# Dense diffusion: the bias laid into PSUM and h copied out by ScalarE, and every third chunk's reaction added on VectorE

## The chip, the cores and the metric

The kernel runs on one core of a Trainium2 chip. The metric is the device time in microseconds of one execution. Before the change it is 8789.54 us, the median of three runs (8778.61 to 8794.08).

## What is computed

The reference passes node features x (100000 x 64) through four graph layers, each on the normalised x and each added back to it. The change lies in the dense half of the first layer, where every node, without its edges, needs

```python
h = jnp.maximum(_layernorm(x, axis=-1), 0.0)
...
h = x @ W.T + b
...
norm = deg_inv_sqrt[row] * deg_inv_sqrt[col]
agg = jax.ops.segment_sum(norm[:, None] * h[col], row, num_segments=n)
diffusion = ALPHA * (agg - h)
reaction = BETA * jax.nn.relu(h)
return h + diffusion + reaction
```

with ALPHA = 0.05 and BETA = 1.5, and then x + the result. The dense stage writes two things for each node: h times its inverse root degree (to be gathered along the edges later), and the base 0.95 h + x + 1.5 relu(h), divided by 0.05 times the inverse root degree, so that the edge sums can be added to it and scaled once.

## The kernel before, in words

The stage is `diffusion_dense` (L703). It cuts the nodes into 49 chunks (STEPS) of 128 partitions x 16 nodes x 64 features, so a chunk is a tile of 128 x 1024 floats, 512 KB. Five engines work on it, each with its own queue, executed in order. `pipeline` (L68) writes each queue: for round c it walks the list `order` and issues each stage with delay d for chunk c - d; the middle rounds run in a loop unrolled six times (slots=DEEP). Engines meet through semaphores: `wait_ge` holds a queue until a count is reached, `once_past` waits for the chunk some rounds back, `held` is a wait on GpSimd. All engines meet at the end of the stage.

Of one chunk b:

- SyncE loads x (L738) once x_free says that its buffer, one of six, is free.
- VectorE `centre` (L698 to L700, in `mean_off`) takes the mean off. ScalarE `norm` (L782) squares, VectorE `variance` (L754) sums the squares, ScalarE `root` (L787) takes the square root, VectorE `scale` (L759, L760) divides. The small sums and inverses lie in PSUM.
- TensorE `turn` transposes (L683, eight), ScalarE `turn` copies this out with a relu (L792, into hT), and TensorE multiplies by the weights (L691, sixteen) into one of two buffers psH.
- VectorE `close` adds the bias row out of psH into h0 (L767), and then blends 0.95 h0 + x into hi (L769).
- ScalarE `positive` makes 1.5 relu(h0) in rl (L797).
- GpSimd `mix` makes lo = h0 times the inverse root degree (L831), adds rl to hi (L837) and scales hi (L839). Behind L831 it also gives x_free (L833) and `scaled`.
- ScalarE stores lo twice and hi once (L802 to L804) and gives o_free when the three have landed; an output buffer is reused after six chunks.

The order by hand of VectorE's round c is scale(c-2), variance(c-1), close(c-3), centre(c) (L773); that of ScalarE is norm(c-1), root(c-1), turn(c-2), positive(c-3), store(c-5), landed(c-6) (L810); TensorE has one stage, GpSimd one.

Of the kernel before, what the change touches and what calls it, by code (L numbers as in the profile page):

```python
# [21 lines left out]
P = 128  # L22
D = 64
# [144 lines left out]
def held(eng, sem, value, passed):  # L168


    eng.wait_ge(sem, value)
    eng.sem_inc(passed, 1)  # L172
# [18 lines left out]
def grouped(ap, width):  # L191
    return ap.rearrange("p (g f) -> p g f", f=width)
# [510 lines left out]
def diffusion_dense(nc, g, a):  # L703
# [3 lines left out]
    with Room(nc, g, "dd") as r:  # L707
# [8 lines left out]
        stored = [r.sem(f"stored{k}") for k in range(DEEP)]  # L716
        last_in = r.sem("last_in")
        grow = r.sb("grow", [P, COLS])
        x_free, o_free, link_s, squared, centred, summed, rooted, normed, turned, evac, product, h_made, mixed, relued, scaled, ready, cleared, lo_made, blended = (r.sem(n) for n in (
            "x_free", "o_free", "link", "squared", "centred", "summed", "rooted", "normed", "turned", "evac", "product", "h_made", "mixed", "relued", "scaled", "ready", "cleared", "lo_made", "blended"))  # L720
        with nc.Block() as block:
            @block.sync
            def _(sp):
                sp.sem_inc(x_free, DEEP)
                view = a["x"]

                def load(b):
                    sp.wait_ge(x_free, b.number + 1)
                    if isinstance(b.number, int) and b.number == STEPS - 1:
                        sp.dma_start(x[b.slot][:, LAST_FULL * D:W], g.zeros[:, LAST_FULL * D:W]).then_inc(cleared, 16)  # L730
                        sp.wait_ge(cleared, 16)
                        sp.dma_start(grouped(x[b.slot][:, 0:LAST_FULL * D], D),
                                     view[CHUNK * (STEPS - 1):N - LAST_REST, :].rearrange("(j p) d -> p j d", p=P)).then_inc(last_in, 16)
                        sp.dma_start(x[b.slot][0:LAST_REST, LAST_FULL * D:(LAST_FULL + 1) * D], view[N - LAST_REST:N, :]).then_inc(x_in[b.slot], 16)
                        sp.wait_ge(last_in, 16)
                    else:
                        whole = view[0:(STEPS - 1) * CHUNK, :].rearrange("(c j p) d -> c p j d", p=P, j=J)
                        sp.dma_start(grouped(x[b.slot][:, :], D), whole[b.number]).then_inc(x_in[b.slot], 16)  # L738
                pipeline(sp, load, slots=DEEP)

            @block.vector
            def _(dve):
                link = Link(dve, link_s)

                def centre(b):
                    s = b.slot
                    link.restart()
                    dve.wait_ge(x_in[s], 16 * b.nth)
                    mean_off(nc, link, x[s][:, :], cen[s][:, :], sums[:, s, :], J).then_inc(centred, 1)

                def variance(b):
                    s = b.slot
                    dve.wait_ge(squared, b.number + 1)
                    nc.vector.tensor_reduce(sd[:, s, :], grouped(sq[s % 2][:, :], D), AXX, ALU.add).then_inc(summed, 1)  # L754

                def scale(b):
                    s = b.slot
                    dve.wait_ge(rooted, b.number + 1)
                    link(nc.vector.reciprocal(inverse[:, s, :], sd[:, s, :]))  # L759
                    nc.vector.tensor_tensor(grouped(cen[s][:, :], D), grouped(cen[s][:, :], D), spread(inverse[:, s, :], D), ALU.mult).then_inc(normed, 1)  # L760

                def close(b):
                    s = b.slot
                    dve.wait_ge(product, b.number + 1)
                    dve.wait_ge(scaled, b.number + 1)
                    dve.wait_ge(o_free, b.number + 1)
                    nc.vector.tensor_tensor(grouped(h0[s % 2][:, :], D), grouped(psH[s % 2][:, :], D), each_group(g.w["b0"][:, :], J), ALU.add).then_inc(h_made, 1)  # L767
                    dve.wait_ge(h_made, b.number + 1)
                    nc.vector.scalar_tensor_tensor(hi[s][:, :], h0[s % 2][:, :], 0.95, x[s][:, :], ALU.mult, ALU.add).then_inc(blended, 1)  # L769

                link(nc.vector.reciprocal(grow[:, :], g.dis[:, :]))
                link(nc.vector.tensor_scalar(grow[:, :], grow[:, :], 20.0, None, ALU.mult))
                pipeline(dve, order=[(2, scale), (1, variance), (3, close), (0, centre)], slots=DEEP)  # L773

            @block.scalar
            def _(act):
                def norm(b):
                    s = b.slot
                    act.wait_ge(centred, b.number + 1)
                    if not (isinstance(b.number, int) and b.number < 2):  # L780
                        act.wait_ge(summed, b.number - 1)
                    nc.scalar.activation(sq[s % 2][:, :], cen[s][:, :], ACT.Square).then_inc(squared, 1)  # L782

                def root(b):
                    s = b.slot
                    act.wait_ge(summed, b.number + 1)
                    nc.scalar.activation(sd[:, s, :], sd[:, s, :], ACT.Sqrt, bias=g.eps[:, :], scale=1.0 / D).then_inc(rooted, 1)  # L787

                def turn(b):
                    s = b.slot  # L790
                    act.wait_ge(turned, b.number + 1)
                    nc.scalar.activation(hT[s % 2][:, :], psT[:, :], ACT.Relu).then_inc(evac, 1)  # L792

                def positive(b):
                    act.wait_ge(h_made, b.number + 1)
                    once_past(act, mixed, b, 2)
                    nc.scalar.activation(rl[b.slot % 2][:, :], h0[b.slot % 2][:, :], ACT.Relu, scale=1.5).then_inc(relued, 1)  # L797

                def store(b):
                    s = b.slot  # L800
                    act.wait_ge(ready, b.number + 1)
                    act.dma_start(chunk_of(g.t0, b.number), lo[s][:, :]).then_inc(stored[s], 16)  # L802
                    act.dma_start(chunk_of(g.acc0[0], b.number), lo[s][:, :]).then_inc(stored[s], 16)
                    act.dma_start(chunk_of(g.acc0[1], b.number), hi[s][:, :]).then_inc(stored[s], 16)  # L804

                def landed(b):
                    act.wait_ge(stored[b.slot], 48 * b.nth)
                    act.sem_inc(o_free, 1)
                act.sem_inc(o_free, DEEP)
                pipeline(act, order=[(1, norm), (1, root), (2, turn), (3, positive), (5, store), (6, landed)], slots=DEEP)  # L810

            @block.tensor
            def _(pe):
                def turn(b):
                    s = b.slot
                    pe.wait_ge(normed, b.number + 1)
                    transpose_pairs(nc, psT, cen[s], g.ident, J // 2).then_inc(turned, 1)
                    pe.wait_ge(evac, b.number + 1)
                    once_past(pe, h_made, b, 2)
                    times(nc, psH[s % 2], hT[s % 2], g.w["w0"], J // 2).then_inc(product, 1)  # L820
                pipeline(pe, order=[(0, turn), (2, nothing)], slots=DEEP)

            @block.gpsimd
            def _(pool):
                pool.sem_inc(scaled, 2)

                def mix(b):
                    s = b.slot
                    at = bass.ds(b.number * J, J)
                    held(pool, h_made, b.number + 1, g.passed)  # L830
                    nc.gpsimd.tensor_tensor(grouped(lo[s][:, :], D), grouped(h0[s % 2][:, :], D), spread(g.dis[:, at], D), ALU.mult).then_inc(lo_made, 1)  # L831
                    held(pool, blended, b.number + 1, g.passed)
                    pool.sem_inc(x_free, 1)  # L833
                    held(pool, relued, b.number + 1, g.passed)
                    held(pool, lo_made, b.number + 1, g.passed)
                    pool.sem_inc(scaled, 1)
                    nc.gpsimd.tensor_tensor(hi[s][:, :], hi[s][:, :], rl[s % 2][:, :], ALU.add).then_inc(mixed, 1)  # L837
                    held(pool, mixed, b.number + 1, g.passed)
                    nc.gpsimd.tensor_tensor(grouped(hi[s][:, :], D), grouped(hi[s][:, :], D), spread(grow[:, at], D), ALU.mult).then_inc(ready, 1)  # L839
                pipeline(pool, mix, slots=DEEP)  # L840

# [1233 lines left out]
```

## Time and profile before

| | before |
|---|---|
| median of three runs | 8789.54 us |
| the profiled execution, device time | 8797.8 us |
| its span, first to last instruction | 8796.0 us |
| VectorE busy in the span | 4568.8 us (52%) |
| GpSimd busy | 3860.5 us (44%) |
| ScalarE busy | 1608.1 us (18%) |
| TensorE busy | 4764.7 us (54%) |

The shares are means over a dozen stages with different limits and say little of one stage. Dense diffusion lies at about 313 to 714 us of the span; stretches, timelines and groups of instructions below are of that part. In a timeline each line is an instruction (or several alike, xN) with its start, its length, its output and inputs; a bracket at its end gives the idle time of the engine just ahead of it and what ended that. In the names buffer numbers are left out: dd_h is h0, dd_t is lo, dd_base is hi.

### The profile page before, as it was taken

How to read it: one execution, taken by the hardware profiler on the slowest of the kernel's cores; microseconds unless marked ns; L12 is line 12 of the kernel's file. 1: busy time of each engine (PE TensorE's matmuls, PEld its weight loads, DVE VectorE, ACT ScalarE, POOL GpSimd, SP SyncE). 2: the span in 40 equal slices, each digit the busy share in tenths (PEclk: the TensorE clock that was granted, in tenths of full speed). 3: DMA queues.
4: the chain of work that ended last, by engine and by line, in shares of the span. 5: the costliest groups of instructions: out<-in, count | busy, mean ns of one | idle time of the engine just before them, and what ended most of it. 6: DMA issues, size and time to landing. Idle time of an engine off the chain costs nothing. (4 is left out here: it accounts for less than half of the span.)

```text
span 8796.0 us, 101433 instructions
## 1 busy us (share of the span) xinstructions
PE 4764.7 (54%) x31645; PEld 4225.7 (48%) x31722; DVE 4568.8 (52%) x5769; ACT 1608.1 (18%) x2242; POOL 3860.5 (44%) x3348
## 2 busy tenths in 40 slices
PE   4663357307678444454673545556876116811497
PEld 2453346206678344444673545555876005710375
DVE  6995432456678465556861222227887006800257
ACT  0241123103334111112340000002433000000001
POOL 0496657317740466665015555550001771067305
PEclk9766689758889776666896677678998558955699
DMA  4496667782227322222462222224787001120008
GB/s 182 130 275 175 142 139 142 232 310 62 62 90 245 102 69 65 69 69 66 159 224 62 81 81 79 80 78 141 251 306 284 15 14 36 47 76 12 6 1 234
DMA packets 852130, 1076.51 MB, mean 122 GB/s; under 512 B 590703, under 2 KB 603396, under 8 KB 850636
## 3 DMA queue, kind: packets, MB, share of 16 engines
q1 hardware_dynamic: 548972, 794.54, 27.9%
q0 software_dynamic: 144256, 90.12, 6.8%
q10 hardware_dynamic: 158560, 187.31, 6.4%
q8 instruction: 212, 3.47, 0.2%
q14 instruction: 130, 1.06, 0.0%
HBM read 633.88 MB, written 444.06 MB: 123 GB/s over the span
## 5 line engine op out<-in xcount | busy, mean ns | idle before, releaser
L847 POOL DMA_INDIRECT gc_msgs<-t,src_rows x784 | 782.9, 999 | 1527.8 <-POOLq L147 850.0
L1923 PE MATMUL gc_ring<-gc_msgs,gc_hot 128*128 x4736 | 676.2, 287 | 813.1 <-issue 794.5
L1923 PEld LDWEIGHTS gc_ring<-gc_msgs,gc_hot 128*128 128x128 f32 x4736 | 625.9, 201 | 821.5 <-issue 815.4
L847 POOL DMA_INDIRECT at2s_ends<-h,src_rows x392 | 372.0, 949 | 923.3 <-POOLq L147 445.7
L901 POOL DMA_INDIRECT acc<-de_sums,de_put x392 | 607.2, 1549 | 324.8 <-issue 159.5
L1949 DVE TENSOR_TENSOR gcn_acc<-gcn_acc,gc_ring 128x512 f32 x148 | 101.7, 687 | 1180.9 <-remote 853.6
L847 POOL DMA_INDIRECT at1s_ends<-x,src_rows x392 | 411.7, 1050 | 672.9 <-POOLq L147 383.6
L847 POOL DMA_INDIRECT re_rows<-x,src_rows x392 | 450.7, 1150 | 161.1 <-issue 123.5
L1035 PE MATMUL de_ring<-de_win,de_pick 128*128 x2368 | 343.5, 305 | 277.4 <-DMA de_win<-t 277.4
L1035 PEld LDWEIGHTS de_ring<-de_win,de_pick 128*128 128x128 f32 x2368 | 323.5, 217 | 299.8 <-issue 293.8
L847 POOL DMA_INDIRECT at1s_ends<-x,dst_rows x392 | 396.0, 1010 | 119.5 <-issue 118.9
L1403 PE MATMUL re_psR<-w_rel,re_own 128*128 128x128 f32 x3136 | 411.4, 294 | 42.9 <-issue 41.2
L1403 PEld LDWEIGHTS re_psR<-w_rel,re_own 128*128 128x128 f32 x3136 | 400.9, 210 | 50.6 <-issue 50.6
L847 POOL DMA_INDIRECT at2s_ends<-h,dst_rows x392 | 369.9, 944 | 119.5 <-issue 119.5
L691 PE MATMUL at2s_psY<-w_skip_a,at2s_xT 128*128 128x128 f32 x784 | 179.1, 401 | 396.1 <-DVE at2s_out L1609 394.5
L2022 ACT ACTIVATE gf_uT<-gf_psT 128x512 f32<-128x512 f32 x49 | 29.3, 597 | 1990.3 <-PE gf_psT L683 1990.3
L1938 DVE TENSOR_TENSOR gc_hot<-gc_fixed,steep 128x2048 f32<-128x2048 f32 x148 | 337.8, 2283 | 64.5 <-DMA gcn_acc<-t 32.3
L691 PEld LDWEIGHTS at2s_psY<-w_skip_a,at2s_xT 128*128 128x128 f32 x784 | 156.5, 297 | 417.4 <-DVE at2s_out L1609 414.2
L1340 DVE SCALAR_TENSOR_TENSOR re_own<-re_types,re_relation,re_hT 128x1024 f32<-128x1024 f32 x196 | 246.5, 1282 | 186.9 <-remote 115.2
L683 PE MATMUL at1s_psX<-ident,at1s_xd 128*128 128x128 f32 x392 | 98.2, 379 | 402.9 <-ACT at1s_xT L1558 291.5
L1205 PE MATMUL at1w_ps<-at1w_local,at1w_hot 128*128 (+1 forms) x2368 | 283.4, 278 | 55.8 <-issue 22.7
L1205 PE MATMUL at2w_ps<-at2w_local,at2w_hot 128*128 (+1 forms) x2368 | 283.2, 278 | 56.2 <-issue 22.1
(472 smaller groups left out, 11899.1 us busy)
## 6 DMA issues: line engine op xcount, KB each, us to landing
rew_win<-x SPq DMA_DIRECT2D x74, 544.0 KB, 4.0
at1w_win<-g SPq DMA_DIRECT2D x74, 544.0 KB, 4.0
at2w_win<-g SPq DMA_DIRECT2D x74, 544.0 KB, 4.0
de_near<-same SPq DMA_DIRECT2D x74, 512.0 KB
de_win<-t SPq DMA_DIRECT2D x74, 512.0 KB
x<-rew_win SPq DMA_DIRECT2D x74, 512.0 KB, 2.9
h<-at1w_win SPq DMA_DIRECT2D x74, 512.0 KB, 2.9
h<-at2w_win SPq DMA_DIRECT2D x74, 512.0 KB, 2.9
```

The costliest lines, as they stand in the source:

```text
L683: last = nc.tensor.transpose(to[:, k * P:(k + 1) * P], src[:, k * P:(k + 1) * P], ident[:, :])
L691: last = nc.tensor.matmul(to[:, k * wide:(k + 1) * wide], left[:, k * P:(k + 1) * P], weight[:, :], start=start, stop=stop, skip_group_che ...
L847: nc.gpsimd.indirect_dma_start(buf[:, t * width:(t + 1) * width], None, table, bass.IndirectOffsetOnAxis(ap=rows[:, t:t + 1], axis=0)).the ...
L901: nc.gpsimd.indirect_dma_start(g.acc0[j % SUMS], bass.IndirectOffsetOnAxis(ap=put[:, j:j + 1], axis=0), sums[:, j * D:(j + 1) * D], None, ...
L1035: done = nc.tensor.matmul(ring[:, bass.ds(both[n], 2 * D)], pick[u % 2][:, n, :], win[k][:, bass.ds(both[HALF + n], 2 * D)], start=False, ...
L1205: done = nc.tensor.matmul(ps[k][:, (S - 1 - n) * SLOT:S * SLOT][:, bass.ds(at[n], SLOT)], hot[k][:, n, :], local[k][:, bass.ds(at[n], SLOT ...
L1340: nc.vector.scalar_tensor_tensor(own[q][:, :], types[s][:, :], relation[:, q:q + 1], hT[s][:, :], ALU.is_equal, ALU.mult).then_inc(masked[ ...
L1403: last = nc.tensor.matmul(psR[s][:, t * P:(t + 1) * P], own[q][:, t * P:(t + 1) * P], each_group(g.w["rel"][:, q * D:(q + 1) * D], 2), sta ...
L1923: done = nc.tensor.matmul(ring[:, bass.ds(to[n], SLOT)], hot[k][:, n, :], each_group(msgs[:, bass.ds(of[n], MID)], SLOT // MID), start=Fal ...
L1938: nc.vector.tensor_tensor(hot[m % 2][:, :, :], each_group(fixed[:, 0:P], S), spread(g.steep[:, m * S:(m + 1) * S], P), ALU.is_equal).then_ ...
L1949: nc.vector.tensor_tensor(grouped(window, MID), grouped(window, MID), slots[(m - 1) % 2][:, :, 0:MID], ALU.add).then_inc(added, 1)
L2022: nc.scalar.activation(uT[b.slot % 2][:, :], psT[b.slot % 2][:, :], ACT.Copy).then_inc(evac, 1)
```

## The change

Before the matrix product, ScalarE writes the bias row, repeated over the groups, into psH (`preload`); TensorE accumulates onto it (start=False), after four products with zeros that open the four PSUM banks once. ScalarE then copies h out of psH into h0 and makes the relu out of psH too (`positive`). VectorE's close waits for that copy (h_made) and only blends; in the chunks of slot 0 and 3, every third one, it also adds rl to hi, in place of GpSimd (`on_dve`). GpSimd waits for o_free itself, since VectorE's wait no longer stands ahead of h.

```diff
@@ -716,8 +716,15 @@
         stored = [r.sem(f"stored{k}") for k in range(DEEP)]
         last_in = r.sem("last_in")
         grow = r.sb("grow", [P, COLS])
...
+
+        def on_dve(b):
+            return b.slot % 3 == 0
+
+        def pool_sums(b):
+            return (b.nth - 1) * (DEEP - DEEP // 3) + sum(k % 3 != 0 for k in range(b.slot + 1))
+
...
         with nc.Block() as block:
             @block.sync
             def _(sp):
@@ -761,12 +768,14 @@
 
                 def close(b):
                     s = b.slot
-                    dve.wait_ge(product, b.number + 1)
-                    dve.wait_ge(scaled, b.number + 1)
+                    dve.wait_ge(h_made, b.number + 1)
                     dve.wait_ge(o_free, b.number + 1)
-                    nc.vector.tensor_tensor(grouped(h0[s % 2][:, :], D), grouped(psH[s % 2][:, :], D), each_group(g.w["b0"][:, :], J), ALU.add).then_inc(h_made, 1)
-                    dve.wait_ge(h_made, b.number + 1)
-                    nc.vector.scalar_tensor_tensor(hi[s][:, :], h0[s % 2][:, :], 0.95, x[s][:, :], ALU.mult, ALU.add).then_inc(blended, 1)
+                    blend = nc.vector.scalar_tensor_tensor(hi[s][:, :], h0[s % 2][:, :], 0.95, x[s][:, :], ALU.mult, ALU.add)
+                    if on_dve(b):
+                        link(blend)
+                        dve.wait_ge(relued, b.number + 1)
+                        blend = nc.vector.tensor_tensor(hi[s][:, :], hi[s][:, :], rl[s % 2][:, :], ALU.add)
+                    blend.then_inc(blended, 1)
 
                 link(nc.vector.reciprocal(grow[:, :], g.dis[:, :]))
                 link(nc.vector.tensor_scalar(grow[:, :], grow[:, :], 20.0, None, ALU.mult))
@@ -791,10 +800,22 @@
                     act.wait_ge(turned, b.number + 1)
                     nc.scalar.activation(hT[s % 2][:, :], psT[:, :], ACT.Relu).then_inc(evac, 1)
 
+                def preload(b):
+                    once_past(act, h_made, b, 2)
+                    once_past(act, relued, b, 2)
+                    nc.scalar.activation(grouped(psH[b.slot % 2][:, :], D), each_group(g.w["b0"][:, :], J), ACT.Copy).then_inc(biased, 1)
+
                 def positive(b):
-                    act.wait_ge(h_made, b.number + 1)
-                    once_past(act, mixed, b, 2)
-                    nc.scalar.activation(rl[b.slot % 2][:, :], h0[b.slot % 2][:, :], ACT.Relu, scale=1.5).then_inc(relued, 1)
+                    act.wait_ge(product, b.number + 1)
+                    act.wait_ge(scaled, b.number + 1)
+                    nc.scalar.activation(h0[b.slot % 2][:, :], psH[b.slot % 2][:, :], ACT.Copy).then_inc(h_made, 1)
+                    if not (isinstance(b.number, int) and b.number < 2):
+                        of = Batch(b.number - 2, (b.slot - 2) % DEEP, b.nth - (b.slot < 2))
+                        if on_dve(of):
+                            act.wait_ge(blended, of.number + 1)
+                        else:
+                            act.wait_ge(mixed, pool_sums(of))
+                    nc.scalar.activation(rl[b.slot % 2][:, :], psH[b.slot % 2][:, :], ACT.Relu, scale=1.5).then_inc(relued, 1)
 
                 def store(b):
                     s = b.slot
@@ -807,7 +828,8 @@
                     act.wait_ge(stored[b.slot], 48 * b.nth)
                     act.sem_inc(o_free, 1)
                 act.sem_inc(o_free, DEEP)
-                pipeline(act, order=[(1, norm), (1, root), (2, turn), (3, positive), (5, store), (6, landed)], slots=DEEP)
+                act.wait_ge(opened, 1)
+                pipeline(act, order=[(1, norm), (1, root), (2, preload), (2, turn), (3, positive), (5, store), (6, landed)], slots=DEEP)
 
             @block.tensor
             def _(pe):
@@ -816,8 +838,11 @@
                     pe.wait_ge(normed, b.number + 1)
                     transpose_pairs(nc, psT, cen[s], g.ident, J // 2).then_inc(turned, 1)
                     pe.wait_ge(evac, b.number + 1)
-                    once_past(pe, h_made, b, 2)
-                    times(nc, psH[s % 2], hT[s % 2], g.w["w0"], J // 2).then_inc(product, 1)
+                    pe.wait_ge(biased, b.number + 1)
+                    times(nc, psH[s % 2], hT[s % 2], g.w["w0"], J // 2, start=False).then_inc(product, 1)
+                for half in (psH[0][:, 0:512], psH[0][:, 512:W], psH[1][:, 0:512], psH[1][:, 512:W]):
+                    cleaned = nc.tensor.matmul(half, g.zeros[:, 0:P], g.zeros[:, 0:512], start=True, stop=True)
+                cleaned.then_inc(opened, 1)
                 pipeline(pe, order=[(0, turn), (2, nothing)], slots=DEEP)
 
             @block.gpsimd
@@ -828,14 +853,16 @@
                     s = b.slot
                     at = bass.ds(b.number * J, J)
                     held(pool, h_made, b.number + 1, g.passed)
+                    held(pool, o_free, b.number + 1, g.passed)
                     nc.gpsimd.tensor_tensor(grouped(lo[s][:, :], D), grouped(h0[s % 2][:, :], D), spread(g.dis[:, at], D), ALU.mult).then_inc(lo_made, 1)
                     held(pool, blended, b.number + 1, g.passed)
                     pool.sem_inc(x_free, 1)
-                    held(pool, relued, b.number + 1, g.passed)
                     held(pool, lo_made, b.number + 1, g.passed)
                     pool.sem_inc(scaled, 1)
-                    nc.gpsimd.tensor_tensor(hi[s][:, :], hi[s][:, :], rl[s % 2][:, :], ALU.add).then_inc(mixed, 1)
-                    held(pool, mixed, b.number + 1, g.passed)
+                    if not on_dve(b):
+                        held(pool, relued, b.number + 1, g.passed)
+                        nc.gpsimd.tensor_tensor(hi[s][:, :], hi[s][:, :], rl[s % 2][:, :], ALU.add).then_inc(mixed, 1)
+                        held(pool, mixed, pool_sums(b), g.passed)
                     nc.gpsimd.tensor_tensor(grouped(hi[s][:, :], D), grouped(hi[s][:, :], D), spread(grow[:, at], D), ALU.mult).then_inc(ready, 1)
                 pipeline(pool, mix, slots=DEEP)
```

## Rows read from the trace of the kernel before

**Rows 1.** Busy time of a stretch: columns PE, PEld, DVE, ACT, POOL, clock, DMA, GB/s.
```profile
360.00:650.00 290.00, 189.48 (x914) 167.77 (x914) 284.77 (x306) 125.61 (x153) 269.50 (x115) 0.65 0.97 275
```

**Rows 2.** Timeline of VectorE (DVE) over one chunk: start us, us, engine, line.
```profile
440.19 1.21 DVE L754 TENSOR_REDUCE dd_sd<-dd_sq 128x16 f32<-128x1024 f32 x1
441.32 1.21 DVE L767 TENSOR_TENSOR dd_h<-dd_psH,b_b 128x1024 f32<-128x1024 f32 x1
442.56 1.27 DVE L769 SCALAR_TENSOR_TENSOR dd_base<-dd_h,dd_x 128x1024 f32<-128x1024 f32 x1
443.76 1.21 DVE L698 TENSOR_REDUCE dd_few<-dd_x 128x16 f32<-128x1024 f32 x1
...
445.22 1.22 DVE L700 TENSOR_TENSOR dd_cen<-dd_x,dd_few 128x1024 f32<-128x1024 f32 x1
...
446.64 1.22 DVE L760 TENSOR_TENSOR dd_cen<-dd_cen,dd_few 128x1024 f32<-128x1024 f32 x1
447.78 1.21 DVE L754 TENSOR_REDUCE dd_sd<-dd_sq 128x16 f32<-128x1024 f32 x1
```

**Rows 3.** Timeline of ScalarE (ACT) over the same chunk.
```profile
441.43 0.31 ACT L787 ACTIVATE dd_sd<-dd_sd,eps 128x16 f32<-128x16 f32 x1 [1.50 <-DVE dd_sd L754]
441.64 1.00 ACT L792 ACTIVATE dd_hT<-dd_psT 128x1024 f32<-128x1024 f32 x1
442.56 1.06 ACT L797 ACTIVATE dd_rl<-dd_h 128x1024 f32<-128x1024 f32 x1
...
446.55 1.06 ACT L782 ACTIVATE dd_sq<-dd_cen 128x1024 f32<-128x1024 f32 x1 [2.93 <-DVE dd_cen L700]
```

**Rows 4.** Timeline of GpSimd (POOL) over the same chunk.
```profile
440.85 1.90 POOL L839 TENSOR_TENSOR dd_base<-dd_base,dd_grow 128x1024 f32<-128x1024 f32 x1 [0.24 <-POOL dd_base L837]
442.78 2.81 POOL L831 TENSOR_TENSOR dd_t<-dd_h,dis 128x1024 f32<-128x1024 f32 x1
445.94 2.35 POOL L837 TENSOR_TENSOR dd_base<-dd_base,dd_rl 128x1024 f32<-128x1024 f32 x1 [0.35 <-POOL dd_t L831]
```

**Rows 5.** Timeline, the first chunk and one near the end, VectorE and GpSimd.
```profile
335.67 1.22 DVE L769 SCALAR_TENSOR_TENSOR dd_base<-dd_h,dd_x 128x1024 f32<-128x1024 f32 x1
335.92 2.73 POOL L831 TENSOR_TENSOR dd_t<-dd_h,dis 128x1024 f32<-128x1024 f32 x1 [232.75 <-DVE dd_h L767]
...
689.75 2.36 POOL L837 TENSOR_TENSOR dd_base<-dd_base,dd_rl 128x1024 f32<-128x1024 f32 x1 [0.26 <-POOL dd_t L831]
...
690.33 2.86 DVE L769 SCALAR_TENSOR_TENSOR dd_base<-dd_h,dd_x 128x1024 f32<-128x1024 f32 x1
```

**Rows 6.** Groups of ScalarE instructions by line: busy us, mean ns, idle before.
```profile
L1184 ACT ACTIVATE at1w_ps<-at1w_blank 128x1024 f32<-128x1024 f32 x72 | 74.1, 1028 | 14.6 <-DVE at1w_win L1249 14.4
...
L1557 ACT ACTIVATE at1s_eaT<-at1s_psE 128x256 f32<-128x256 f32 x49 | 19.2, 392 | 0.0
...
L1547 ACT ACTIVATE at1s_sd<-at1s_sd,eps 128x32 f32<-128x32 f32 x49 | 15.7, 321 | 117.0 <-DVE at1s_sd L1579 93.0 <-issue 23.9
...
L641 ACT ACT_TABLE_LOAD x1 | 1.3, 1283 | 102.4 <-PEq L147 102.4
```

**Rows 7.** DMA issues of the stage: count, KB each, median us to landing.
```profile
dd_x<-in_x SPq DMA_DIRECT2D x48, 512.0 KB, 7.1
```

**Rows 8.** Stage start and TensorE: a stretch (columns as Rows 1) and timeline rows.
```profile
312.00:320.00 8.00, 0.00 (x0) 0.00 (x0) 7.17 (x5) 0.00 (x0) 0.00 (x0) 0.50 0.92 173
...
321.12 1.06 ACT L782 ACTIVATE dd_sq<-dd_cen 128x1024 f32<-128x1024 f32 x1 [9.67 <-DVE dd_cen L700]
...
327.51 1.97 PE L683 MATMUL dd_psT<-ident,dd_cen 128*128 128x128 f32 x8 [23.11 <-DVE dd_cen L760]
...
451.01 3.78 PE L691 MATMUL dd_psH<-w_w,dd_hT 128*128 128x128 f32 x16 [1.11 <-ACT dd_hT L792]
```

**Rows 9.** Timeline, the last variance and the last GpSimd instruction of the stage.
```profile
684.09 1.21 DVE L754 TENSOR_REDUCE dd_sd<-dd_sq 128x16 f32<-128x1024 f32 x1
...
707.16 1.90 POOL L839 TENSOR_TENSOR dd_base<-dd_base,dd_grow 128x1024 f32<-128x1024 f32 x1 [0.18 <-POOL dd_base L837]
```

More of the change, by code:

```diff
@@ L718, in diffusion_dense @@
         grow = r.sb("grow", [P, COLS])
-        x_free, o_free, link_s, squared, centred, summed, rooted, normed, turned, evac, product, h_made, mixed, relued, scaled, ready, cleared, lo_made, blended = (r.sem(n) for n in (
-            "x_free", "o_free", "link", "squared", "centred", "summed", "rooted", "normed", "turned", "evac", "product", "h_made", "mixed", "relued", "scaled", "ready", "cleared", "lo_made", "blended"))
+        def on_dve(b):
+            return b.slot % 3 == 0
+        def pool_sums(b):
+            return (b.nth - 1) * (DEEP - DEEP // 3) + sum(k % 3 != 0 for k in range(b.slot + 1))
+        x_free, o_free, link_s, squared, centred, summed, rooted, normed, turned, evac, product, h_made, biased, opened, mixed, relued, scaled, ready, cleared, lo_made, blended = (r.sem(n) for n in (
+            "x_free", "o_free", "link", "squared", "centred", "summed", "rooted", "normed", "turned", "evac", "product", "h_made", "biased", "opened", "mixed", "relued", "scaled", "ready", "cleared", "lo_made", "blended"))
         with nc.Block() as block:
```

## Prediction

> **What bounds the kernel now.** Only the diffusion_dense stage (about 313 to 714 us of the span) is touched, and every engine meets at its end, so what this stage gains or loses is gained or lost by the kernel. I read the table of stretches first: in the steady part of the stage VectorE is busy 284.77 of 290 us, GpSimd 269.50, ScalarE 125.61 [rows 1]. Then the timeline of VectorE over one chunk [rows 2]: from one variance (L754) to the next is 447.78 - 440.19 = 7.59 us, and each instruction starts where the one before ends. VectorE is the bound. GpSimd is nearly as full: its three instructions of 1.90, 2.81 and 2.35 us with the gaps between them fill 7.6 us too [rows 4]. ScalarE [rows 3] waits for others in between; the reader should see where: L787 starts 0.03 us after L754 ends (441.40 to 441.43), and its queue behind L787 holds everything that follows. That is harmless today, because VectorE's close (L767, L769) waits for nothing that ScalarE makes in the same round.
>
> **The change: the wait it makes.** In round c VectorE runs scale(c-2), variance(c-1), close(c-3), centre(c); ScalarE runs norm(c-1), root(c-1), then the new preload(c-2), turn(c-2), positive(c-3). Root(c-1) waits for variance(c-1) of the same round. The copy that makes h of chunk c-3 stands behind it in ScalarE's queue, and VectorE's close(c-3), the next thing after variance(c-1), now waits for that copy. Queued behind the waiting close on VectorE are centre(c), scale and the next variance, for which the next root waits. So there is now a ring: variance, root, preload, turn, copy, blend, centre, scale, variance. It costs, from the end of variance to the start of the blend:
> - Root starts at 0.03; the next activation starts 0.21 after it, as L792 does behind L787 [rows 3]: 0.24.
> - Preload: not in this stage before. The same form, an activation that copies a row spread over groups from SBUF into 1024 columns of PSUM, takes 1.03 us at L1184 [rows 6]; the nearest rows on both sides are 1.00 (L792) and 1.06 us (L797) [rows 3]. I take 1.03 as the same operation, less the 0.08 by which two activations overlap (L792 of 1.00 us, next start 0.92 later): turn starts at 1.19.
> - Turn: 0.92, as now, so the copy starts at 2.11. Copy: 1.00 us as L792, which also reads 1024 columns of PSUM (bounds 1.00 and 1.06 as above), ends at 3.11; blend at 3.14.
> Today this stretch is L754's end to L769's start, 442.56 - 441.40 = 1.16, filled by L767, which is removed. The difference is +1.98 us. The blend today takes 1.27 us because it first waits for GpSimd (below); alone it takes 1.22 [rows 5], so -0.05. **Each close: +1.93 us.** The round becomes 7.59 + 1.93 = 9.52 us.
>
> **The add on VectorE, every third chunk.** VectorE's instructions with two SBUF inputs and GpSimd's do not run at the same time. GpSimd's L837 ran from 689.75 to 692.11; L769, begun at 690.33, ended at 693.19, 1.08 after it [rows 5]. The other way round, L769 ended at 443.83 and L831, begun at 442.78, at 445.59, 1.76 later [rows 2, 4]. The Trainium skill (GPSIMD Engine Reference, Key points) says that GpSimd shares its SBUF interfaces with VectorE and contends with instructions with two SBUF inputs; these rows agree, and without the rule the sum would be that of the rival "VectorE first" below.
> GpSimd will be idle when h comes: its 7.6 us fit into 9.52. In the first chunk, where it was idle too, L831 starts 0.25 us after L769 [rows 5]. So the blend goes first and L831 waits. When the blend ends, L831 takes its turn (1.76), while the add waits 0.03 for the blend's signal, finds GpSimd running, and ends 1.08 after it. The add so costs 1.76 + 1.08 = 2.84 us; its lower bound is 1.25, a 1.22 us instruction with the 0.03 of its wait, if VectorE goes first. No row shows who wins there; I take 2.84, as L831 has waited since before the blend ended. Relu (ends 2.11 + 0.92 + 1.00 = 4.03) is ready before the add is (4.39). **Each third close: +1.93 + 2.84 = +4.77 us.**
> What GpSimd saves (2.35 us and a gap in each third chunk) is worth nothing, as it is no longer the bound.
>
> **Edits at nothing, and their cover.**
> - ScalarE's activations fit: 1.06 + 0.31 + 1.03 + 3 x 1.00 = 5.4 us in 9.5; the three store issues follow the relu, and norm waits for centre, over 2 us later. Norm still ends before variance needs it (now 447.61 against 447.78 [rows 2, 3]), since ScalarE is idle when centre ends, as now. No table is loaded for Copy: at1s runs Copy (L1557) beside its square root (L1547), and of three table loads in the trace (L641, L1656, L1788) none lies there [rows 6].
> - Product: the copy needs 16 matmuls behind the turn of the round before, 3.78 us at most [rows 8]: ready about 2.2 + 3.9 = 6.1 us into that round, and needed 9.5 + 2.1 into it: 5 us of cover. Accumulating onto the bias may lengthen them within that.
> - GpSimd's new wait for o_free, and x_free which in each third chunk comes after the add: loads land 7.1 us after their issue [rows 7] and have three rounds, 28 us. Uncovered, this would be the same 2.8 us that the add costs.
> - The four clearing matmuls: eight 128-column products take 3.78 us at granted clock 0.50 (1.2 GHz), so 16 of these widths take about 7.6. TensorE is idle from 313 to 327.5 and ScalarE's first work is at 321.12 [rows 8]: nothing, or 1 us once.
>
> **The sum.** From the first to the last variance lie 46 closes, 16 of them with the add: 30 x 1.93 + 16 x 4.77 = 134.2 us. In the first round the copy waits for the first product behind the preload: about 1.3 us, an estimate. After the last variance GpSimd works off three chunks, 23.8 us now (685.30 to 709.06 [rows 9]): it will start 2.0 us later and has one add of 2.35 less, but collides more: zero. Together +135.5 us. The profiled execution took 8797.8 us, 8.3 above the median; it would become 8933, the median 8789.5 + 135.5 = 8925 us, 1.5% slower.
>
> **Rivals.**
> - VectorE first: the add wins against the waiting L831 (or the two don't exclude each other there). Add 1.25 instead of 2.84: 16 x 1.59 = 25 us less, 8900. For it: the add asks only 0.03 us after the release. Against it: L831 is already in line. Chance 0.15.
> - Faster, balance of loads: h is there when VectorE asks, and its own sum decides: L767 gone (1.24), one add in three (1.25): -1.24 + 0.42 = -0.82 a chunk, 49 x 0.82 = 40 us, 8749; with adds of 2.84, only 14 us (-1.24 + 0.95 = -0.29 a chunk), 8775. The Trainium skill (GPSIMD Engine Reference, Key points) counts VectorE as about twice as fast in elementwise work; L837's 2.35 us against 1.22 agrees. It decides only if ScalarE finishes the copy before variance of the same round ends. Against it stands the order of ScalarE's queue, which waits for that variance first. Chance 0.05, split between faster (0.03) and within 0.2% (0.02).
> - GpSimd late: if its chunk takes over 9.5 us, the blend falls behind L839 and waits up to 1.90: 30 x 1.9 = 57 us more, 8982. Its row sum of 7.6 leaves 1.9 of slack. Chance 0.06.
> - The edit does not do what it says: adds stay cheap and h is no later (a wait met earlier than I read): 8790, chance 0.02.
> The forecast has 0.72.
>
> **How the numbers follow.** Terms of the forecast: 0.06 us either way on preload and copy, and 0.1 on signals, over 49 rounds are some 8 us; with the runs' spread, 8912 to 8940. The range takes in "VectorE first" and some of "late": 8888 to 8950. Slower by over 0.2% (some 18 us, about what a measurement of this kernel can tell from no change): 0.72 + 0.15 + 0.06 = 0.93; within 0.2%: 0.04; faster: 0.03.
>
> **What would show it.** In the changed trace: rounds of about 9.5, 9.5 and 12.4 us from variance to variance; VectorE idle about 3.1 us before each blend, released by ScalarE's copy; ScalarE back to back from root to relu; the add at some 2.8 us, ending 1.1 us after GpSimd's first product; GpSimd with gaps before each h. It is wrong if VectorE runs without gaps, if the rounds are all alike, or if the copy is released by the product and not by the queue ahead of it.

## The result and the profile after

The changed kernel takes 8907.78 us, the median of 7 runs (8900.20 to 8923.46), against 8779.67 us for the kernel before in 8 runs (8761.72 to 8794.39). The ratio is 1.0148, with a 95% interval of 1.0134 to 1.0161: slower by 118 to 141 us. The medians differ by 128.1 us; the forecast was 135.5 us.

The stretch that answers to [rows 1], same columns, with the stretch's own line:

```profile
360.00:650.00 290.00, 153.42 (x671) 135.68 (x672) 200.79 (x205) 139.21 (x166) 170.90 (x75) 0.57 0.65 202
```

VectorE is busy for 200.79 of 290 us, where it was 284.77. GpSimd falls from 269.50 to 170.90. Nobody is full any more; yet the stage is longer. What ends VectorE's idle time is the only row of its waits between 360 and 780 us (waiting line, releaser, us in total, times, longest):

```profile
DVE dd_base L773 <- ACT dd_h L811: 128.9, 41, 3.1
```

ScalarE's waits in the same stretch are these two alone; none is ended by TensorE (PE):

```profile
ACT dd_sq L791 <- DVE dd_cen L700: 157.0, 40, 5.8
ACT dd_sd L796 <- DVE dd_sd L761: 59.4, 40, 1.5
```

The timeline after, with rows for the start of the stage, two rounds without the add (441.45 to 460.51), one with it (460.51 to 472.88) and the end. L761 is the variance, L773 the blend, L777 VectorE's add; L796, L806, L801 and L811 are ScalarE's root, preload, turn and copy; L857 and L866 are GpSimd's first and last products (L831 and L839 before).

```profile
313.44 5.12 PE L844 MATMUL dd_psH<-zeros 128*128 128x512 f32 x8 [8.18 <-PEq L147]
322.04 1.06 ACT L791 ACTIVATE dd_sq<-dd_cen 128x1024 f32<-128x1024 f32 x1 [9.73 <-DVE dd_cen L700]
339.13 1.22 DVE L773 SCALAR_TENSOR_TENSOR dd_base<-dd_h,dd_x 128x1024 f32<-128x1024 f32 x1 [4.46 <-ACT dd_h L811]
...
441.45 1.21 DVE L761 TENSOR_REDUCE dd_sd<-dd_sq 128x16 f32<-128x1024 f32 x1
442.70 0.31 ACT L796 ACTIVATE dd_sd<-dd_sd,eps 128x16 f32<-128x16 f32 x1 [1.50 <-DVE dd_sd L761]
442.91 1.01 ACT L806 ACTIVATE dd_psH<-b_b 128x1024 f32<-128x1024 f32 x1
443.86 1.00 ACT L801 ACTIVATE dd_hT<-dd_psT 128x1024 f32<-128x1024 f32 x1
444.76 1.01 ACT L811 ACTIVATE dd_h<-dd_psH 128x1024 f32<-128x1024 f32 x1
445.81 1.22 DVE L773 SCALAR_TENSOR_TENSOR dd_base<-dd_h,dd_x 128x1024 f32<-128x1024 f32 x1 [3.14 <-ACT dd_h L811]
446.95 1.22 DVE L698 TENSOR_REDUCE dd_few<-dd_x 128x16 f32<-128x1024 f32 x1
450.98 1.21 DVE L761 TENSOR_REDUCE dd_sd<-dd_sq 128x16 f32<-128x1024 f32 x1
...
460.51 1.21 DVE L761 TENSOR_REDUCE dd_sd<-dd_sq 128x16 f32<-128x1024 f32 x1
464.87 1.23 DVE L773 SCALAR_TENSOR_TENSOR dd_base<-dd_h,dd_x 128x1024 f32<-128x1024 f32 x1 [3.14 <-ACT dd_h L811]
465.19 2.66 POOL L857 TENSOR_TENSOR dd_t<-dd_h,dis 128x1024 f32<-128x1024 f32 x1 [2.01 <-ACT dd_h L811]
466.12 2.81 DVE L777 TENSOR_TENSOR dd_base<-dd_base,dd_rl 128x1024 f32<-128x1024 f32 x1
469.43 1.90 POOL L866 TENSOR_TENSOR dd_base<-dd_base,dd_grow 128x1024 f32<-128x1024 f32 x1 [1.58 <-DVE dd_base L777]
472.88 1.21 DVE L761 TENSOR_REDUCE dd_sd<-dd_sq 128x16 f32<-128x1024 f32 x1
...
818.62 1.21 DVE L761 TENSOR_REDUCE dd_sd<-dd_sq 128x16 f32<-128x1024 f32 x1
842.15 1.90 POOL L866 TENSOR_TENSOR dd_base<-dd_base,dd_grow 128x1024 f32<-128x1024 f32 x1 [0.26 <-POOL dd_t L857]
```

Read it as the ring of the prediction. L761 ends at 442.66, ScalarE begins root at 442.70 and then runs four activations without a gap (preload, turn, copy and the relu, which is not shown); the blend begins at 445.81, 0.04 us after the copy ends. From L761 to L761 it is 450.98 - 441.45 = 9.53 us, again 9.53, and 472.88 - 460.51 = 12.37 us in the round with the add. In that round L857 begins at 465.19, waits for the blend (ends at 466.10), ends at 467.85; the add begins at 466.12 and ends at 468.93, 1.08 after L857.

To compare kernels I use the length of the stage, from the start of the first L698 to the end of GpSimd's last product: before, 318.39 to 709.06, 390.7 us; after, 319.25 to 844.05, 524.8 us, so +134.1 us. In the table below each stage length is from one profiled execution and is compared with these 390.7 us; each ratio compares the medians with runs of the kernel before from the same series.

### The profile page after: what moved, and what is told of

The parts are those of the page before. It is cut to its first block and busy times, and to the rows that moved or that the text cites. A ratio compares the mean times of both kernels' runs of the same rounds, so it can differ in the third digit from the quotient of the medians.

```text
span 8921.0 us, 101658 instructions
## 1 busy us (share of the span) xinstructions
PE 4784.8 (54%) x31653; PEld 4241.4 (48%) x31730; DVE 4557.3 (51%) x5737; ACT 1693.8 (19%) x2340; POOL 3813.0 (43%) x3331
## 3 DMA queue, kind: packets, MB, share of 16 engines
q14 instruction: 130, 1.06, 0.0%
## 5 line engine op out<-in xcount | busy, mean ns | idle before, releaser
L1232 PE MATMUL rew_ps<-rew_local,rew_hot 128*128 (+1 forms) x2368 | 283.5, 278 | 54.5 <-issue 39.6
```

The source lines that it names most:

```text
L1232: done = nc.tensor.matmul(ps[k][:, (S - 1 - n) * SLOT:S * SLOT][:, bass.ds(at[n], SLOT)], hot[k][:, n, :], local[k][:, bass.ds(at[n], SLOT ...
```

## Experiments

| kernel | stage, us | against before | ratio of times, 95% interval |
|---|---|---|---|
| before | 390.7 | | 1 |
| the change | 524.8 | +134.1 | 1.0148 (1.0134 to 1.0161) |
| ScalarE's part alone | 481.2 | +90.5 | 1.0095 (1.0075 to 1.0115) |
| the add alone | 435.6 | +44.9 | 1.0042 (1.0026 to 1.0057) |
| h ahead of preload | 439.7 | +49.0 | 1.0056 (1.0039 to 1.0073) |
| preload twice | 573.8 | +183.1 | 1.0199 (1.0173 to 1.0225) |
| the add from PSUM | 498.8 | +108.1 | 1.0120 (1.0098 to 1.0141) |
| the blend from PSUM | 349.6 | -41.1 | 0.9947 (0.9927 to 0.9967) |

### The two parts, each alone

ScalarE's part alone, from the changed kernel:

```diff
         def on_dve(b):
-            return b.slot % 3 == 0
+            return False
         def pool_sums(b):
-            return (b.nth - 1) * (DEEP - DEEP // 3) + sum(k % 3 != 0 for k in range(b.slot + 1))
+            return b.number + 1
```

> ScalarE's part of the change alone: GpSimd adds the reaction in every chunk. Theory (a ring through ScalarE's queue sets the round, the add on VectorE comes on top): every round from variance to variance is 9.53 us, VectorE waits 3.14 us before each blend, none of the 2.81 us adds; the stage is 46 x 1.93 + 1 = about 90 us longer than before, 45 us shorter than with the whole change. Rival (GpSimd's relief in a third of the chunks is worth its 2.35 us): slower than the whole change, rounds of about 10.5 us throughout.

Its timeline of VectorE, one round:

```profile
475.56 1.21 DVE L761 TENSOR_REDUCE dd_sd<-dd_sq 128x16 f32<-128x1024 f32 x1
479.91 1.23 DVE L773 SCALAR_TENSOR_TENSOR dd_base<-dd_h,dd_x 128x1024 f32<-128x1024 f32 x1 [3.14 <-ACT dd_h L811]
485.09 1.21 DVE L761 TENSOR_REDUCE dd_sd<-dd_sq 128x16 f32<-128x1024 f32 x1
```

Rounds of 9.53 us throughout, the same 3.14 us of waiting, and a stage 43.6 us shorter than with the whole change. GpSimd does all its adds again and it costs nothing: relieving it was worth nothing.

The add alone, in the kernel before (on_dve, pool_sums, GpSimd without the add in these chunks, and the waits of GpSimd and ScalarE are as in the change, and not shown):

```diff
-                    nc.vector.scalar_tensor_tensor(hi[s][:, :], h0[s % 2][:, :], 0.95, x[s][:, :], ALU.mult, ALU.add).then_inc(blended, 1)
+                    blend = nc.vector.scalar_tensor_tensor(hi[s][:, :], h0[s % 2][:, :], 0.95, x[s][:, :], ALU.mult, ALU.add)
+                    if on_dve(b):
+                        link(blend)
+                        dve.wait_ge(relued, b.number + 1)
+                        blend = nc.vector.tensor_tensor(hi[s][:, :], hi[s][:, :], rl[s % 2][:, :], ALU.add)
+                    blend.then_inc(blended, 1)
```

> The other part alone: the kernel before, with VectorE adding the reaction in every third chunk; bias and h stay on VectorE. Theory (the add waits for GpSimd's product, which has stood in line since the blend, and then takes 1.08 us): the add takes 2.81 us, rounds of about 7.5, 7.6 and 10.4 us, 16 x 2.84 = about +43 to +45 us; with the first experiment this makes up the whole change. Rival (the add costs its own 1.25 us and relieves GpSimd, which was nearly full): +20 us or less.

Its timeline of VectorE, a round with the add (L776 is the blend, L780 the add):

```profile
488.12 1.21 DVE L761 TENSOR_REDUCE dd_sd<-dd_sq 128x16 f32<-128x1024 f32 x1
490.49 1.37 DVE L776 SCALAR_TENSOR_TENSOR dd_base<-dd_h,dd_x 128x1024 f32<-128x1024 f32 x1
491.90 2.81 DVE L780 TENSOR_TENSOR dd_base<-dd_base,dd_rl 128x1024 f32<-128x1024 f32 x1
498.66 1.21 DVE L761 TENSOR_REDUCE dd_sd<-dd_sq 128x16 f32<-128x1024 f32 x1
```

The add takes the same 2.81 us and its round 10.54 us, against 7.55 and 7.70 us for the two rounds without it. The two parts give 90.5 + 44.9 = 135.4 us, the whole change 134.1: they add up, and each is a loss by itself.

### The ring

The order of ScalarE's queue, in the changed kernel:

```diff
-                pipeline(act, order=[(1, norm), (1, root), (2, preload), (2, turn), (3, positive), (5, store), (6, landed)], slots=DEEP)
+                pipeline(act, order=[(1, norm), (1, root), (3, positive), (2, preload), (2, turn), (5, store), (6, landed)], slots=DEEP)
```

> The whole change, but in ScalarE's queue the copy of h and its relu stand ahead of preload and turn instead of behind them. Theory (VectorE waits for the queue, not for the product): the copy starts 0.21 us after root, so the wait before the blend falls from 3.14 to about 1.27 us, each round is 1.87 us shorter (7.66, 7.66, 10.5), 46 x 1.87 = 86 us less than the change, +49 us against before. Rival (the copy waits for TensorE's product): VectorE's wait stays at 3.1 us, the copy is released by the product, no gain.

Timeline of VectorE:

```profile
475.71 1.21 DVE L761 TENSOR_REDUCE dd_sd<-dd_sq 128x16 f32<-128x1024 f32 x1
478.20 1.23 DVE L773 SCALAR_TENSOR_TENSOR dd_base<-dd_h,dd_x 128x1024 f32<-128x1024 f32 x1 [1.28 <-ACT dd_h L811]
483.38 1.21 DVE L761 TENSOR_REDUCE dd_sd<-dd_sq 128x16 f32<-128x1024 f32 x1
```

The wait falls from 3.14 to 1.28 us and the round to 7.67; the stage is 85.1 us shorter than the change's (forecast 86). Not one instruction is removed, so neither the price of ScalarE's activations nor a late product can be the cause: only which instruction stands ahead of which in ScalarE's queue has changed.

The other direction, a second dose of one member of the ring (`again` is a new semaphore, its declaration is not shown):

```diff
+                    nc.scalar.activation(grouped(psH[b.slot % 2][:, :], D), each_group(g.w["b0"][:, :], J), ACT.Copy).then_inc(again, 1)
+                    act.wait_ge(again, b.number + 1)
                     nc.scalar.activation(grouped(psH[b.slot % 2][:, :], D), each_group(g.w["b0"][:, :], J), ACT.Copy).then_inc(biased, 1)
```

> The whole change with the preload done twice, the second after the first has ended: a second dose of one member of the ring. Theory (everything between root and copy in ScalarE's queue lies in the ring): each round longer by 1.01 + 0.04 us, 46 x 1.05 = about +48 us against the change, VectorE's wait 4.2 us. Rival (ScalarE, idle half of the time, has room): no change.

Timeline of VectorE:

```profile
485.19 1.21 DVE L761 TENSOR_REDUCE dd_sd<-dd_sq 128x16 f32<-128x1024 f32 x1
490.61 1.23 DVE L773 SCALAR_TENSOR_TENSOR dd_base<-dd_h,dd_x 128x1024 f32<-128x1024 f32 x1 [4.20 <-ACT dd_h L813]
495.79 1.21 DVE L761 TENSOR_REDUCE dd_sd<-dd_sq 128x16 f32<-128x1024 f32 x1
```

The wait is 4.20 us, 1.06 more, and the stage 49.0 us longer than the change's (forecast 48), although in the change ScalarE is idle for half of the stretch shown first. Its idle time is not at the place in the queue where the work is put.

### The price of the add

In the changed kernel, the relu of the third chunks goes back into psH and the add reads it there (preload then also waits for the blend of two chunks before):

```diff
-                        blend = nc.vector.tensor_tensor(hi[s][:, :], hi[s][:, :], rl[s % 2][:, :], ALU.add)
+                        blend = nc.vector.tensor_tensor(hi[s][:, :], hi[s][:, :], psH[s % 2][:, :], ALU.add)
...
                     once_past(act, relued, b, 2)
+                    once_past(act, blended, b, 2)
...
-                    nc.scalar.activation(rl[b.slot % 2][:, :], psH[b.slot % 2][:, :], ACT.Relu, scale=1.5).then_inc(relued, 1)
+                    to = psH if on_dve(b) else rl
+                    nc.scalar.activation(to[b.slot % 2][:, :], psH[b.slot % 2][:, :], ACT.Relu, scale=1.5).then_inc(relued, 1)
```

> The whole change, but in the chunks whose add is on VectorE ScalarE writes the relu back into psH, and the add reads it there, so that only one of its inputs lies in SBUF. Theory (two SBUF inputs and GpSimd exclude each other): the add takes 1.2 us though L857 of GpSimd runs beside it, 1.6 us less in each of 16 rounds, 25 us less than the change. Rival (an add in place behind the blend takes 2.8 us by itself): the add stays at 2.8 us, same time as the change.

Timeline of VectorE and GpSimd (L859 is GpSimd's first product):

```profile
488.61 1.23 DVE L773 SCALAR_TENSOR_TENSOR dd_base<-dd_h,dd_x 128x1024 f32<-128x1024 f32 x1 [3.15 <-ACT dd_h L812]
488.93 2.67 POOL L859 TENSOR_TENSOR dd_t<-dd_h,dis 128x1024 f32<-128x1024 f32 x1 [1.92 <-ACT dd_h L812]
489.87 1.22 DVE L777 TENSOR_TENSOR dd_base<-dd_base,dd_psH 128x1024 f32<-128x1024 f32 x1
```

The add now takes 1.22 us in the middle of L859, and L859 is no longer for it (2.67 us, as in the change). The stage is 26.0 us shorter than the change's, 25 forecast. So 1.59 us of each add was the wait for GpSimd. The blend, which still reads two tiles in SBUF, still holds L859 up. The Trainium skill (SBUF — State Buffer, section "SBUF: two separate sides") calls the ports that VectorE and GpSimd share an exclusive lock: of a VectorE instruction with two SBUF inputs and a GpSimd instruction that reads SBUF, whichever starts first holds it for the whole instruction. The rows here agree, with 1.22 against 2.81 us for the same add.

### The ring cut

The experiments point to a version in which VectorE's blend doesn't wait for ScalarE's copy at all. It reads h where the product and the bias lie, in psH; ScalarE's copy for GpSimd follows the blend; all adds are on GpSimd (on_dve and pool_sums as in the first experiment):

```diff
-                    dve.wait_ge(h_made, b.number + 1)
+                    dve.wait_ge(product, b.number + 1)
...
-                    blend = nc.vector.scalar_tensor_tensor(hi[s][:, :], h0[s % 2][:, :], 0.95, x[s][:, :], ALU.mult, ALU.add)
+                    blend = nc.vector.scalar_tensor_tensor(hi[s][:, :], psH[s % 2][:, :], 0.95, x[s][:, :], ALU.mult, ALU.add)
...
-                    act.wait_ge(product, b.number + 1)
+                    act.wait_ge(blended, b.number + 1)
                     act.wait_ge(scaled, b.number + 1)
```

> The ring cut at its root: VectorE's blend reads h out of psH and waits for the product alone; ScalarE's copy waits for the blend; every add is on GpSimd. Theory: no wait of VectorE on ScalarE is left in the round, and the blend, with one input in SBUF, no longer excludes GpSimd; VectorE's own sum is 7.59 - 1.24 = 6.35 us, GpSimd's 1.90 + 2.35 + 1.90 and its gaps 6.63, so rounds of about 6.6 us set by GpSimd: 46 x 0.97 = 42 to 45 us less than before. Rival 1 (the extra work of ScalarE, 5.4 us and the issues of the stores, binds whatever the order): rounds of 7.6 us or more. Rival 2 (DMA, 0.97 busy at 7.6 us a chunk, becomes the bound): rounds stay near 7.3 us or more and VectorE waits for x or GpSimd for o_free.

Part of its timeline, first VectorE and GpSimd, then ScalarE and its queue (ACTq: L823 is the first store, L825 the third), and its stretch from 360 to 640 us (columns as [rows 1]):

```profile
480.97 1.90 POOL L857 TENSOR_TENSOR dd_t<-dd_h,dis 128x1024 f32<-128x1024 f32 x1
483.23 2.37 POOL L864 TENSOR_TENSOR dd_base<-dd_base,dd_rl 128x1024 f32<-128x1024 f32 x1 [0.36 <-POOL dd_t L857]
484.19 1.22 DVE L761 TENSOR_REDUCE dd_sd<-dd_sq 128x16 f32<-128x1024 f32 x1 [0.37 <-ACT dd_sq L791]
485.33 1.22 DVE L773 SCALAR_TENSOR_TENSOR dd_base<-dd_psH,dd_x 128x1024 f32<-128x1024 f32 x1
485.85 1.90 POOL L866 TENSOR_TENSOR dd_base<-dd_base,dd_grow 128x1024 f32<-128x1024 f32 x1 [0.24 <-POOL dd_base L864]
487.71 1.91 POOL L857 TENSOR_TENSOR dd_t<-dd_h,dis 128x1024 f32<-128x1024 f32 x1
490.93 1.22 DVE L761 TENSOR_REDUCE dd_sd<-dd_sq 128x16 f32<-128x1024 f32 x1 [0.36 <-ACT dd_sq L791]
```

```profile
481.17 0.34 ACTq L823 DMA_DIRECT2D t<-dd_t  x1
...
482.09 0.77 ACTq L825 DMA_DIRECT2D acc<-dd_base  x1
483.10 1.06 ACT L791 ACTIVATE dd_sq<-dd_cen 128x1024 f32<-128x1024 f32 x1 [0.43 <-issue]
```

```profile
360.00:640.00 280.00, 180.30 (x1022) 164.62 (x1021) 265.11 (x297) 211.80 (x254) 255.08 (x125) 0.78 0.95 313
```

It is faster than both kernels: 8681.88 us against 8729.60 us for the kernel before in the same series, ratio 0.9947 (0.9927 to 0.9967), the stage 41.1 us shorter (42 to 45 expected). The blend starts behind the variance without a wait. L857 takes 1.90 us, as alone, since the blend no longer shuts it out. GpSimd runs from one instruction to the next, 6.74 us from L857 to L857, and is the bound: all 48 such intervals of the stage lie between 6.69 and 6.74 us. VectorE ran ahead at first, in rounds of mostly 6.3 us; here it waits 0.37 us for ScalarE's square, a wait that the expectation did not have. This too is a matter of ScalarE's queue: the square stands behind the three stores of finished tiles, whose issue ends at 482.86 us (the first begins at 481.17), and begins at 483.10.

This version takes away two things at once, VectorE's wait for the copy and the blend's turn-taking with GpSimd, and no run separates them. An estimate from rows: without the second, GpSimd's three instructions would still fill the 7.6 us of [rows 4], so the first alone would hardly have gained on the kernel before.

Both rivals fall: ScalarE does the same activations as in the first experiment and carries them at 6.7 us a round, and the DMA engines, 0.95 busy, move 313 GB/s where they moved 275.

## Why the prediction was right, and where it was off

- **The ring.** Forecast 3.14 us from variance to blend, measured 3.14; the round 9.52, measured 9.53. The two ring experiments moved this wait down and up by the amounts worked out from the queue.
- **The add.** Which of the two gets its turn after the blend was open; I took GpSimd. It is so: 17 adds with a median of 2.81 us, none below 2.70, and a round longer by 12.37 - 9.53 = 2.84 us, as forecast. The rival "VectorE first" falls by these; the add from PSUM shows that exclusion is what the add pays for. "GpSimd late" falls too: the blend takes 1.23 us, and it is GpSimd that waits for h (2.01 us before L857 at 465.19).
- **GpSimd's relief.** Worth nothing, as forecast: 43.6 us less with all adds back on it. Its new wait for o_free ended four of its waits between 360 and 780 us, each of 1.9 us, no longer than the 2.01 us that it waits for h elsewhere, and none of VectorE's.
- **The sum.** First to last variance it is 495.5 us (323.13 to 818.62), and was 361.9 (322.21 to 684.09): +133.6 where the steps gave 134.2 + 1.3. The step that was a little off is the round before: I took the one round of [rows 2], 7.59 us, but the 46 rounds from 332.53 to 684.09 have a mean of 7.64, since some blends wait longer for GpSimd. That is 46 x 0.05 = 2.3 us too much. The 1.3 us of the first round is there (4.46 - 3.14 = 1.32).
- **The tail.** Forecast zero; from the last variance to the end of GpSimd's last product it is 24.2 us (819.83 to 844.05), and was 23.8.
- **The clearing matmuls.** I put some 7.6 us for them, from rows at the lower clock. They took 5.12 us, in a stretch with a granted clock of 0.71 (313.44 to 318.56), and ended 3.5 us before ScalarE's first work: nothing, as forecast, with more room.
- **Accumulating onto the bias.** TensorE's eight products with the weights (sixteen rows in the trace) still take 2.05 us at their fastest and 3.78 us in most rounds. ScalarE's copy, which now waits for them in VectorE's place, never had to wait between 360 and 780 us.
- **The whole kernel.** The stage grew by 134.1 us, the medians by 128.1. In the profiled pair the rest of the kernel is 9 us shorter (8921.0 - 524.8 against 8796.0 - 390.7). Runs of one kernel differ by over 20 us and the interval reaches to 141 us, so this remainder is not told from noise. But in all seven comparisons of the table the medians moved towards slower by 1 to 13 us less than the stage, so part of it may not be noise; all seven rest on the one profiled execution of the kernel before, and the cause stays open.
- **The median.** 8925 us was forecast and 8907.78 measured, below the 8912 to 8940 that the forecast's own terms allowed and inside the wider range. Of the 17 us, 7.4 are the difference (135.5 against 128.1) and 9.9 the median before, 8789.54 in the three runs that the prediction had and 8779.67 in eight. The total lies nearer to the 8900 of "VectorE first" than to 8925 and could not have told the two apart; the rounds and the 2.81 us of the add do.

## What to carry to other kernels

Before work is moved to an idle engine, walk its queue: in a queue that runs in order, new work inherits the wait of everything that stands ahead of it, and if that waits for the very engine that was to be relieved, the two engines take turns instead of overlapping. The Trainium skill (Perfetto Trace Analysis, Optimizing Scalar/DVE Operations) says that with VectorE saturated, offloading some work to ScalarE may make sense. Here ScalarE's activations were the same in a version that lost 90 us, where VectorE waited for their result in the same round, and in one that gained 41, where it did not and its blend also kept out of GpSimd's way. And count what an instruction reads from SBUF: on VectorE beside GpSimd, the same add took 1.22 us with one input in PSUM and 2.81 us with both in SBUF.

## What the runs showed of the hardware

That VectorE and GpSimd take turns was read from the trace before; new is how cheap the way around it is. ScalarE wrote the relu into PSUM in place, at the same 1.0 us, and VectorE's add then ran beside GpSimd's product at full speed. TensorE's granted clock differed too: 0.65 before, 0.57 in the changed kernel's stretch, where TensorE was busy for 153 of 290 us instead of 189, and 0.78 in the blend from PSUM, where it was busy for 180 of 280. TensorE ended no wait of VectorE in any of these stretches.
